# One exponential over two key tiles in the causal attention of a transformer layer

**Profile.** How to read it: one execution, slowest core, us unless ns; L and a number is a source line. 1 busy time by engine, 2 the same in 40 slices (tenths; PEclk the granted TensorE clock), 3 DMA queues, 4 the chain that set the end, 5 groups by cost and what they waited for, 6 DMA issues and landing times.

```text
span 598.4 us, 12555 instructions; the slowest of 8 cores (593.1 to 598.4 us)
## 1 busy us (share of the span) xinstructions
PE 541.1 (90%) x4545; PEld 247.2 (41%) x4545; DVE 264.5 (44%) x437; ACT 319.4 (53%) x449; POOL 178.4 (30%) x206
## 2 busy tenths in 40 slices
PE   0658999999999999999999999899999998987986
PEld 0323444444444444444444444344444443433433
DVE  4474344654554444432222353543434434343564
ACT  1000156776677676666676666666657656563000
POOL 5000045511321301111111133534453444535161
PEclk9988999999999999999999999999999999998979
DMA  7999500011010110300007080222222221221103
GB/s 186 194 214 205 58 3 2 5 41 57 14 50 18 36 36 2 107 1 1 1 2 131 11 142 2 71 71 73 72 71 71 72 71 37 72 71 71 71 1 140
DMA packets 18204, 38.25 MB, mean 64 GB/s; under 512 B 3401, under 2 KB 9569, under 8 KB 18145
## 3 DMA queue, kind: packets, MB, share of 16 engines
q1 hardware_dynamic: 7745, 26.84, 13.5%
q0 software_dynamic: 10400, 10.62, 12.3%
HBM read 39.68 MB, written 8.39 MB: 80 GB/s over the span
## 4 chain that ended last, share of the span: by engine, by line
PE 69%; ACT 8%; issue 7%; DVE 7%; DMA 6%; POOL 1%; ACTq 0%; DVEq 0%; SPq 0%; POOLq 0%
PE fb L526 32%; PE sc L604 11%; PE pv_o L622 8%; PE pv_d L626 7%; ACT p_sb L744 6%; PE sc L529 5%; DMA x_in<-x 4%; PE fb L529 3%; DMA wv<-wqkv 2%; DVE stats L651 2%; DVE stats L652 1%; ACT r_sb L750 1%; DVE wq L712 1%; PE fb L587 1%; PE fb L575 1%
## 5 line engine op out<-in xcount | busy, mean ns | idle before, releaser
L744 ACT ACTIVATE p_sb<-sc 128x1024 bf16<-128x1024 f32 (+1 forms) x320 | 267.8, 891 | 139.2 <-PE sc L604 138.8
L497 POOL TENSOR_TENSOR p_sb<-p_sb,tri_sb 128x256 bf16<-128x256 bf16 x128 | 88.4, 701 | 306.7 <-ACT p_sb L744 305.6
L622 PE MATMUL pv_o<-p_sb,v_sb 128*64 128x512 bf16 (+3 forms) x640 | 111.5, 349 | 3.9 <-POOL p_sb L497 2.0
L626 PE MATMUL pv_d<-p_sb,ones 128*64 128x512 bf16 (+3 forms) x640 | 109.1, 347 | 0.0
L604 PE MATMUL sc<-qa,k_fm 64*128 64x512 bf16 (+3 forms) x640 | 91.8, 349 | 14.9 <-ACT p_sb L744 12.8
L526 PE MATMUL fb<-wv,xnt 128*64 128x512 bf16 x608 | 76.2, 383 | 0.5 <-DVE wq L723 0.5
L515 POOL TENSOR_TENSOR wq<-wq,bfn_bc 128x512 f32<-128x512 f32 x32 | 40.9, 1297 | 84.6 <-DVE xn_b L668 84.6
L526 PE MATMUL fb<-xnt,wk 128*64 128x512 bf16 x496 | 62.6, 383 | 0.0
L526 PE MATMUL fb<-xnt,wq 128*64 128x512 bf16 x496 | 61.7, 382 | 0.0
L735 ACT ACTIVATE ln_t<-mv,eps_t 128x1 f32<-128x1 f32 x32 | 9.4, 294 | 90.7 <-DVE mv L656 90.5
L604 PEld LDWEIGHTS sc<-qa,k_fm 64*128 64x128 bf16 x640 | 24.7, 93 | 77.4 <-issue 71.9
(11 more groups left out here) (72 smaller groups left out, 408.5 us busy)
## 6 DMA issues: line engine op xcount, KB each, us to landing
x_in<-x SPq DMA_DIRECT2D x31, 512.0 KB, 3.6
y<-wq SPq DMA_DIRECT2D x16, 512.0 KB, 2.7
wv<-wqkv POOLq DMA_DIRECT2D x2, 1024.0 KB, 18.6
wq<-wqkv POOLq DMA_DIRECT2D x2, 1024.0 KB, 40.3
wk<-wqkv POOLq DMA_DIRECT2D x2, 1024.0 KB, 47.1
wq<-wffn POOLq DMA_DIRECT2D x1, 2048.0 KB, 16.2
wk<-wproj POOLq DMA_DIRECT2D x1, 2048.0 KB, 15.8
k_fm<-x SPq DMA_DIRECT2D x1, 512.0 KB, 8.8
```

The source lines that it names most:

```text
L497: e.tensor_tensor(part, part, tri01[:].unsqueeze(1).broadcast_to((128, 2, 128)), ALU.mult).then_inc(s_mask, 1)
L622: e.matmul(pv_o[64 * hd:64 * hd + 64, off:512], v_sb[:, ki, (2 * p + hd) * 64:(2 * p + hd + 1) * 64], p_sb[:, n % P_BUFS, hd, off:512], st ...
L626: i = e.matmul(pv_d[64 * hd:64 * hd + 64, off:512], ones[:], p_sb[:, n % P_BUFS, hd, off:512], start=(ki == 0), stop=(ki == 4 * g + 3), ti ...
L744: e.activation(p_sb[:, n % P_BUFS, :, off:512], sc[:, n % 2, :, off:512], AF.Exp, bias=0.0, scale=0.125).then_inc(s_exp, 1)
```

**Old kernel.**

- time, median of 3 runs: 602.04 us (600.8 to 602.4)
- the profiled execution's own time: 599.98 us
- its span, slowest core: 598.4 us
- spans of the 8 cores: 593.1 to 598.4 us
- granted TensorE clock, mean by core: 0.983 to 0.991
- busy: PE, ACT, DVE, POOL: 541.1, 319.4, 264.5, 178.4 us
- busy between 300 and 350 us: PE, ACT: 48.84, 32.69 us of 50

**Task.**

```python
def _L0_attn_ref(x, Wqkv, bqkv, Wproj, bproj):        # L 2048, D 1024, H 16 heads of 64
    q, k, v = jnp.split(x @ Wqkv + bqkv, 3, axis=-1)
    ...
    attn = jnp.einsum('bhqd,bhkd->bhqk', q, k) * scale
    attn = jnp.where(causal[None, None, :, :], attn, -jnp.inf)
    attn = jax.nn.softmax(attn, axis=-1)
    out = jnp.einsum('bhqk,bhkd->bhqd', attn, v)
    ...
    return out @ Wproj + bproj
def _L0_ffn_ref(x, W, b, V_r, C):
    base = jnp.einsum('bsd,od->bso', x, W) + b
    return base + jnp.einsum('bsr,or->bso', jnp.einsum('bsd,dr->bsr', x, V_r), C)

x = x + _L0_attn_ref(_layernorm(x), ...)
x = x + _L0_ffn_ref(_layernorm(x), ...)
```

**Patch.** In ScalarE's program, for key tiles below the diagonal, the step of the even tile waits for the scores of both tiles and for room for both in `p_sb`, and does one exponential over all four banks of `sc` (4 x 512 elements per partition); the step of the odd tile does nothing. The semaphore `s_exp` rises by 2 at its end. Diagonal tiles and all other engines' programs are as before.

```diff
                 elif s[0] == "S":
                     _, n, g, p, ki = s
                     off = 128 * max(0, ki - 4 * g)
+                    if off == 0 and ki != 4 * g:
+
+                        if ki % 2 == 0:
+                            ac.wait_ge(s_s, n + 2)
+                            if n + 1 >= P_BUFS:
+                                ac.wait_ge(s_pv, n - P_BUFS + 2)
+                            e.activation(p_sb[:, n % P_BUFS:n % P_BUFS + 2, :, :], sc[:], AF.Exp, bias=0.0, scale=0.125).then_inc(s_exp, 2)
+                        continue
                     ac.wait_ge(s_s, n + 1)
                     if n >= P_BUFS:
                         ac.wait_ge(s_pv, n - P_BUFS + 1)
```

**Effect.** The changed kernel takes 610.2 us (median) against 601.42 us for the kernel before, measured beside it.

A forecast was written before the change was run, and what follows sets the result against it. TensorE was taken to bound the attention stretch; 7 us at eight-filler batches and 7 us behind first batches made 14, put at 12 since existing waits absorb some, giving 614 us, between 606 and 621.

The forecast's parts named there:

- TensorE bounds the stretch, and ScalarE's saving is worth nothing by itself: Attention stretch: TensorE works nearly without gaps, its standstills add to the span; ScalarE has room on average.
- One wide exponential takes 1.87 us, 0.07 less than two: ScalarE below the diagonal: at 0.84 ns an element, one wide exponential replaces a pair taking 1.94 us.
- The start 0.22 us later: Wide exponential on ScalarE: starts only when both tiles' scores are there, an estimated 0.22 us later.
- An eight-filler batch: Batches with eight filler matmuls: next scores at 309.72 instead of 309.33, 0.39 us lost, about one in five of 96, 7 us.
- Behind the first batch of a head pair, 0.37 us at about 20 of 24 places: TensorE already waits there; the wide exponential ends 0.15 us later and holds the first tile's matmuls too: again 7 us.
- A sixteen-filler batch is safe, with 0.81 us in hand: Batches with sixteen filler matmuls: the two exponentials end 0.81 us before the next scores begin.
- 14 us in sum, put at 12: Whole kernel: two losses of 7 us each, partly taken up by waits that are there anyhow, so 12 us.
- The other side: Were the wide exponential 1.4 us or less, part of TensorE's 12.8 us of waits would go: about 598 us.

**Why the prediction was right in the time and the direction, and wrong in the counts.**

The main cause: ScalarE's exponential holds the PSUM banks into which TensorE writes its scores, and the change hands the first tile's banks back only with the second's. (A batch is two key tiles of one pair of heads, a head pair.) With two narrow exponentials and this late hand-back alone the kernel took 609.55 us against 601.18, +8.4, almost as much as the whole change, +8.8. The late start alone (the exponential waits for both tiles' scores) took 606.31, +5.1, of which 1.4 us was a fall of TensorE's clock on the slowest core of the profiled execution. Both together took 613.44, +12.3, about what the two cost apart; and the wide instruction gives about 3 us of that back, 610.2.

- *TensorE bounds the stretch, and ScalarE's saving is worth nothing by itself.* Held, with a limit. ScalarE's 5.3 us of saved busy time bought no overall gain. But where TensorE waits for the end of the exponential, a shorter one counts: 0.06 us per wide instruction is worth some 3 us, by the kernel with both delays and narrow instructions (613.44) against the change (610.2).
- *One wide exponential takes 1.87 us, 0.07 less than two.* Right: 1.872 us on average, single ones 1.88 against 1.94 for a pair. The rows that it was read from did not settle it, though: 1.94 and 0.87 us are two instructions each, and with the fixed part split evenly between the two they give 1.83. What settles it is a single narrow one, 1.02 us for 1024 elements in the trace before: 1.02 + 1024 x 0.84 ns is 1.88. The Trainium skill, page "ScalarE: Activation LUTs", section "What ACT_TABLE_LOAD costs", gives 186 ns and 0.833 ns per element for an activation with immediate scale and bias, and 93 ns of overlap for two in a row. By these figures of the page I estimate the wide one at 1.89 us and the pair at 1.99; the trace is 1 to 3% below them, and its slope agrees, (1872 - 1446) / 512 = 0.832 ns per element, from the wide exponential and the one cut to 1536 elements.
- *The start 0.22 us later.* Right, although the forecast named no rows for it (four score matmuls take 0.61 us and two 0.39): the exponential starts 0.76 us behind the first score matmul instead of 0.55, 0.21 later.
- *An eight-filler batch (only eight other matmuls between its scores and the PV matmuls) loses 0.39 us.* Right in size: 2.39 to 2.78 us. Wrong in count: I took one batch in five of 96, some 20 and 7 us, from a short stretch of timeline. The trace has 10 of them between the third batch of a head pair and its first diagonal one, which lost 0.35 to 0.65 us each, 4.0 us in all.
- *Behind the first batch of a head pair, 0.37 us at about 20 of 24 places.* Right in size, wrong in count. The forecast took one wait that it had seen there, 0.39 us in the trace before, for the usual case; in that trace TensorE waits there at 6 of the 24 places, 2.3 us of its 12.8 us of waiting for exponentials. With the change 7 of the 24 places lost 0.33 to 0.42 us, 2.6 us in all. Most of the other 17 have sixteen fillers, and belong to the next point.
- *A sixteen-filler batch is safe, with 0.81 us in hand.* This step failed. It nearly holds in mid pair, where the batches from the third to the diagonal, other than the 10 above, lost 0.7 us together, but not in the first two batches of a head pair. The first one lasts 2.72 us, since the PV matmuls in it are those of the diagonal and short, and the next scores can start 0.55 + 1.94 + 0.14 = 2.63 us after its own: 0.09 us in hand, less than the late start takes. In the second the division's logarithm and exponential, 0.6 us each, go before the exponentials on ScalarE, and in the trace before the pair ended at 182.05, already past the start of the next scores at 181.93; only the early hand-back of the first tile kept TensorE going. The late hand-back alone cost 0.22 us at such a place, the change 0.15 to 0.21 us over both batches, at 17 places 2.7 us.
- *14 us in sum, put at 12.* The three counts give 4.0 + 2.6 + 2.7 = 9.3 us, and the attention stretch grew by 9.6. Two overcounts and one missed term set each other off in part, which was luck; the time, 610.2 us, came out within the range but 4 us below the forecast of 614.
- *The other side: with an exponential of 1.4 us, about 598 us.* The run with the wide exponential cut to 1.45 us (a quarter of its columns left out) took 596.05 us, so the price was about right; the wide instruction on all columns takes 1.87.

**What to carry to other kernels.**

When two operations on a pair of buffers are merged, the saving is small, the part of one instruction's fixed cost that had not overlapped with the other, here 0.06 us, and the price is that the double buffer becomes one: the consumer waits for both parts to be filled, and the producer for both to be freed. Before merging, find what waits on the first half's release, not only whether the engine has time on average. Count the tight places over the whole stretch, and look apart at those where the merging engine has other work queued ahead.

**What the runs showed of the hardware.**

One activation over four PSUM banks showed no extra cost: 1872 ns for 2048 elements per partition, against 1446 for 1536 over the same four banks. That is 0.832 ns per element. The narrow ones over two banks in the changed kernel (groups by shape) give 0.842, and carried on to 2048 elements 1886 ns:

```profile
L752 ACT ACTIVATE p_sb<-sc 128x1024 bf16<-128x1024 f32 x32 | 32.8, 1024 | 51.7 <-PE sc L604 51.7
...
L752 ACT ACTIVATE p_sb<-sc 128x256 bf16<-128x256 f32 x32 | 12.1, 377 | 0.0
```

From the end of an exponential to the score matmul that had waited for it, 0.14 us passed (314.49 to 314.63 in the changed kernel), and this is the median of such waits in all six traces.

TensorE's granted clock stayed at 1.00, the 2.4 GHz level, through the attention of the changed kernel on its slowest core, although single stalls grew to 1.43 us. On core 1 of the same execution it was 0.51 for 3.5 us from 507.3 us on, after such a stall. It also fell once on four cores with the late hand-back alone and on one, the slowest, with the late start alone; on no core of the other three kernels did it fall within the attention. The windows of the slowest core with the late start alone (stretch: length, busy us of PE, PEld, DVE, ACT, POOL with counts, granted clock, DMA share, GB/s):

```profile
500.00:507.90 7.90, 5.69 (x48) 2.44 (x44) 4.22 (x7) 5.43 (x8) 4.77 (x4) 0.98 0.23 66
507.90:511.20 3.30, 3.30 (x22) 1.79 (x22) 0.69 (x1) 1.94 (x2) 0.00 (x0) 0.54 0.03 7
511.20:520.00 8.80, 8.80 (x78) 3.71 (x76) 2.31 (x4) 4.86 (x6) 1.28 (x2) 1.00 0.15 60
```

After 7.9 us in which TensorE worked 5.69, the clock was 0.54 for 3.3 us, near the 1.2 GHz level: that batch took 4.33 us where it takes 2.94 in the trace before, 1.4 us of the 5.2 us by which that trace's attention is longer. The longest single stall of TensorE in those 7.9 us was 0.58 us, and longer ones elsewhere in these traces went by without a fall; what tells them apart these runs do not show.
